# A graph layer and a routed feed-forward on one core: in the sort, 13 of 52 columns of the second word are spread by ScalarE and not by VectorE

## The chip, the cores and the metric

The kernel runs on one core of one Trainium2 chip. The metric is device time in microseconds from launch to end; the median of three runs of the kernel before is 3340.39 us. A core has five engines with instruction streams of their own: TensorE (PE in the profile; PEld is its weight load), VectorE (DVE), ScalarE (ACT), GpSimd (POOL) and SyncE (SP). They meet through semaphores: an instruction raises one when it is done, and another engine's stream waits for a value.

## The reference

There are 12500 nodes with 256 features and 212500 edges with a source, a destination and a weight.

```
x = x + segment_sum(edge_weight[:, None] * (layernorm(x) @ W)[dst], src) + b
x = x + moe(layernorm(x))     # a second norm with gamma, beta; 8 experts, the top 2 per token:
                              # y += (gelu(xn @ W1[e] + b1[e]) @ W2[e] + b2[e]) * w[e]
```

## The kernel before

The kernel has three stretches. First (0 to about 505 us) it sorts the edges into 100 lists, one for each tile of 125 nodes, and beside that it computes the layer norm and its product with W (the "features"). Then, tile by tile, GpSimd gathers feature rows by the lists (line 590), TensorE sums them with one-hot matrices and routes the tokens, and groups of tokens go through the experts. At the end the results are brought back and stored. The gather of a tile needs its finished list, so the second stretch starts when the sort has ended.

The sort packs each edge into two 32-bit words and goes through the edges in 32 rounds of 52 columns (128 edges each). A round k has 4 sub-blocks of 13 columns. On VectorE, `sort_round` (lines 753 to 798) does, in order: multiplies the prefix sums that TensorE left (line 757), compares digits for the round after (699), reduces (762), weights (705), makes the two halves of a one-hot of the tile (774, 779), a comparison with the slot number (787, `at_slot`, 52x40 values), and spreads the two words over it: `M[:, :, 0:40] = at_slot * word0` (793) and `M[:, :, 40:80] = at_slot * word1` (795). The last of these raises `s_m`.

TensorE's `sort_round` (1364 to 1378) waits for `s_m`, then for each of the 4 sub-blocks multiplies the one-hot with M in 13 matmuls (`place`, line 1337), then does the prefix sums of two rounds on (`before`, lines 1325 and 1327). ScalarE's `sort_round` (1190 to 1206) turns each placed sub-block into list addresses and a list (`lists_out`, lines 1132 to 1138), which GpSimd stores; `place` of a sub-block waits until the sub-block two before has left its bank.

In rounds 1 to 25 the features run in between, one round of 500 rows behind. On TensorE: transposes (line 1312) after sub-blocks 0 and 2, a feature product (line 1360, half 0) after sub-block 1, and the product of half 1 at the end of the round, after `before`. On ScalarE: the copy of the transposed rows (`xT0_out`, line 1178) after the lists of sub-blocks 0 and 2, the evacuation and store of the product of half 0 (`features_out`, lines 1186 and 1188) after the list of sub-block 1, then the norm of the next rows (1170), the sums of those after (1148, 1153) and their square root (1162), and last the evacuation of the product of half 1. Each stream is executed in the order written, so the next round's first instruction on ScalarE comes after that evacuation. On VectorE the statistics of half of the rows (738, 744) and the reciprocal (750, 751), which waits for the square root, are in the same round.

Of the kernel before, what the change touches and what calls it, by code (L numbers as in the profile page):

```python
# [9 lines left out]
ALU = mybir.AluOpType  # L10
ACT = mybir.ActivationFunctionType
# [65 lines left out]
def gnn_moe(nc, x, src, dst, edge_weight, gnn_W, gnn_b, gamma, beta, Wr, br, W1, b1_cols, W2, b2, out):  # L77
    P = 128
# [17 lines left out]
    BC, SUBS = 13, 4  # L96
    RC = BC * SUBS
# [14 lines left out]

    SL = 40
    MW = 2 * SL + 1
    CPT = 18
    CAP = CPT * P
    FREE = CAP - SL
# [38 lines left out]
    with ctx:  # L156
# [6 lines left out]
        def sem2(name):  # L163
# [34 lines left out]
            ((RC, SL), bf16), ((RC, HB_), bf16), ((RC, HB_), bf16), ((RC, HB_), bf16), ((RC, HB_), f32), ((RC, TILES), bf16), ((RC, TILES), bf16),  # L198
            ((RC, SL), bf16), ((RC, MW), f32), ((TA, D), f32), ((RC,), f32), ((RC,), i32), ((RC,), i32), ((RC,), i32), ((RC, 2), bf16),
            ((KD, D), f32), ((P,), bf16), ((P,), bf16), ((ROUNDS * SUBS,), f32), *[((4 * SL,), bf16)] * 4])  # L200
# [7 lines left out]
        def in_pairs(z):  # L208
            return z.rearrange("p c (h f) -> p c h f", f=2)
        M_bf = M.rearrange("p c w -> p (c w)").bitcast(bf16).rearrange("p (c w) -> p c w", c=RC)  # L210
        words_f = [w.bitcast(f32) for w in (word0, word1)]
# [17 lines left out]
         ysb) = carve(U[:, RING * 2 * D:ARENA], [  # L229
            ((3 * 2 * CPT,), i32), ((3 * 2 * CPT,), f32), ((3 * 2 * CPT,), i32), ((2 * CPT,), i32), ((2 * CPT, 2), i32), ((2 * CPT, 2), i32),  # L230
            ((2 * CPT, D), f32), ((2 * CPT, R), f32), ((4, D), f32), ((2 * KD, R), f32),
            ((NE * KD * H,), f32), ((NE * KH * D,), f32), ((NE * KH,), f32), ((KD, H), f32), ((2, D), f32), ((4, D), f32), ((KD, GT), f32),
# [5 lines left out]
                  + [onehot_rows[:, 4 * r:4 * r + 4, :] for r in range(4)])  # L238
        assert len(y_ring) == YR and 2 * OR + 8 <= 2 * CPT
        edge_wf = edge_w.bitcast(f32)  # L240
# [15 lines left out]

        s_dve, s_pool = sem("s_dve"), sem("s_pool")

        (s_ready, s_digits, s_spread, s_eq4, s_ohp, s_before, s_prod, s_word_f, s_word, s_digit_up, s_digit, s_slot_of, s_oh, s_at, s_m1, s_m, s_main, s_lists,
         s_room) = map(sem, (  # L260
             "s_ready s_digits s_spread s_eq4 s_ohp s_before s_prod s_word_f s_word s_digit_up s_digit s_slot_of s_oh s_at s_m1 s_m s_main s_lists "
             "s_room").split())
        s_list_st = [sem(f"s_list_st{s}") for s in range(LB)]

# [59 lines left out]
        def records_at(t):  # L324
            return (t % 6) * CPT

# [186 lines left out]
        def _(pool):  # L513
# [67 lines left out]
            def gather_tile(t):  # L581
# [6 lines left out]
                u = records_at(t)  # L588
                for c in range(CPT):
                    q.indirect_dma_start(  # L590
# [63 lines left out]
        def _(dve):  # L654
            v = nc.vector
# [12 lines left out]
            for w in words_f:  # L668
                v.memset(w[:, COLS:EC], 1.0)
            step(v.memset(M[:, :, 2 * SL:MW], 1.0))  # L670

# [62 lines left out]
            def stats0(i, h):  # L734

                dve.wait_ge(s_xin[h], (i - h) * 8 + 16)
                for t in range(TA, T0):
                    last = v.bn_stats(stt0[:, 6 * t:6 * t + 6], xin[h][:, t, :])
                last.then_inc(s_stat0, 1)
# [13 lines left out]
            def sort_round(k, s, first, last, feat):  # L753

                cols = bass.ds(k * RC, RC)
                dve.wait_ge(s_before, k * SUBS + SUBS)
                v.tensor_tensor(prod.rearrange("p (s c) b -> p s (c b)", s=BANKS), ps[:, 0:BANKS, 0:XW],  # L757
                                eq4[s].rearrange("p (s c) b -> p s (c b)", s=BANKS), ALU.mult).then_inc(s_prod, 1)
                if not last:
                    ranks_wanted(k + 1, 1 - s)  # L760
                dve.wait_ge(s_prod, k + 1)
                v.tensor_reduce(word_f, prod, AX.X, ALU.add).then_inc(s_word_f, 1)
                if not last:
                    ranks_weighted(k + 1, 1 - s)
                dve.wait_ge(s_word_f, k + 1)
                v.tensor_copy(word_of, word_f).then_inc(s_word, 1)
                if feat:
                    stats0(k, s)
                dve.wait_ge(s_word, k + 1)
                v.tensor_tensor(digit_up, word_of, shift[:, cols], ALU.arith_shift_right).then_inc(s_digit_up, 1)  # L770
                if not first:

                    dve.wait_ge(s_main, k * SUBS - SUBS)
                v.tensor_tensor(in_pairs(oh[s][:, 0:RC // 2, :]),
                                hi[:, bass.ds(k * RC, RC // 2), None, :].broadcast_to([P, RC // 2, TILES // 2, 2]),
                                iota_hi2[:, None, :, :].broadcast_to([P, RC // 2, TILES // 2, 2]), ALU.is_equal)
                dve.wait_ge(s_digit_up, k + 1)
                v.tensor_single_scalar(digit_of, digit_up, 63, ALU.bitwise_and).then_inc(s_digit, 1)
                v.tensor_tensor(in_pairs(oh[s][:, RC // 2:RC, :]),
                                hi[:, bass.ds(k * RC + RC // 2, RC // 2), None, :].broadcast_to([P, RC // 2, TILES // 2, 2]),  # L780
                                iota_hi2[:, None, :, :].broadcast_to([P, RC // 2, TILES // 2, 2]), ALU.is_equal).then_inc(s_oh, 1)
                dve.wait_ge(s_digit, k + 1)
                v.tensor_copy(slot_of, digit_of[:, :, None].broadcast_to([P, RC, 2])).then_inc(s_slot_of, 1)
                if feat:
                    means0(k)
                dve.wait_ge(s_slot_of, k + 1)
                v.tensor_tensor(in_pairs(at_slot), slot_no2, slot_of[:, :, None, :].broadcast_to([P, RC, SL // 2, 2]),  # L787
                                ALU.is_equal).then_inc(s_at, 1)
                dve.wait_ge(s_at, k + 1)
                if not first:  # L790

                    dve.wait_ge(s_main, k * SUBS)
                v.tensor_tensor(M[:, :, 0:SL], at_slot, words_f[0][:, cols, None].broadcast_to([P, RC, SL]),
                                ALU.mult).then_inc(s_m1, 1)
                v.tensor_tensor(M[:, :, SL:2 * SL], at_slot, words_f[1][:, cols, None].broadcast_to([P, RC, SL]),  # L795
                                ALU.mult).then_inc(s_m, 1)
                if feat:
                    scales0(k)

# [294 lines left out]
            last = len(PARTS) - 1  # L1094
# [23 lines left out]
        def _(act):  # L1118
            a = nc.scalar
# [60 lines left out]
            def features_out(m, h, first):  # L1180
# [6 lines left out]
                act.wait_ge(s_hw, m + 1)  # L1187
                act.dma_start(feat_rounds[:, bass.ds(m * 2, 2), :], hw_sb[h]).then_inc(s_hw_st[h], 16)

            def sort_round(k, par, features, normed, deviation):  # L1190

                for s in range(SUBS):
                    lists_out(k, s)
                    if features:
                        m = (k - 1) * 2 + s // 2
                        if s % 2 == 0:
                            xT0_out(m, s // 2, isinstance(k, int) and k == 1)
                        elif s == 1:
                            features_out(m, 0, isinstance(k, int) and k == 1)
                if normed:  # L1200
                    norm0(k, par, isinstance(k, int) and k == 0)
                if deviation:
                    stats0(k + 1, 1 - par)
                    std0(k + 1)
                if features:
                    features_out((k - 1) * 2 + 1, 1, isinstance(k, int) and k == 1)
# [101 lines left out]
        def _(pe):  # L1308
# [23 lines left out]
            def place(n, s, par, first):  # L1332

                if not first:
                    pe.wait_ge(s_room, n - 1)
                for c in range(BC):
                    last = mm(ps[0:TILES, 4 + s % 2, 0:2 * MW], oh[par][:, s * BC + c, :], M_bf[:, s * BC + c, :],  # L1337
                              start=(c == 0), stop=(c == BC - 1))
                last.then_inc(s_main, 1)
# [24 lines left out]
            def sort_round(k, par, first, last, features):  # L1364

                pe.wait_ge(s_oh, k + 1)
                pe.wait_ge(s_m, k + 1)
                for s in range(SUBS):
                    place(k * SUBS + s, s, par, first and s < 2)
                    if features:  # L1370
                        if s % 2 == 0:
                            transpose_x(k - 1, s // 2)
                        elif s == 1:
                            feature_product(k - 1, 0)
                if not last:
                    before(k + 2, False)
                if features:
                    feature_product(k - 1, 1)
# [178 lines left out]
```

## Time and profile before

| what | value |
|---|---|
| runs | 3334.95, 3340.39, 3341.54 us (median 3340.39) |
| the profiled execution | 3338.4 us, of which the span from first to last instruction is 3336.6 |
| busy over the whole span | PE 75%, PEld 65%, DVE 51%, ACT 25%, POOL 71% |
| mean granted TensorE clock | 0.885 of 2.4 GHz |

The shares are means over stretches with different limits: in the sort VectorE is busy nearly always, in the rest it is not. In the rows below, times are microseconds from the span's start, except durations marked as mean nanoseconds of one instruction.

### The profile page before, as it was taken

The numbers are of one execution on the slowest core, as the hardware profiler recorded it, in microseconds if no ns is written. First come the engines' busy times: TensorE is split into PE (matmuls) and PEld (weight loads), VectorE is DVE, ScalarE is ACT, GpSimd is POOL, SyncE is SP. The second block draws the span as 40 slices with busy tenths as digits, with TensorE's granted clock in tenths as the row PEclk, the third lists the DMA queues.
The fourth block names the chain that finished last, engine by engine and source line by source line (L and its number), as shares of the span: only waits on it lengthen the run. The fifth ranks groups of instructions, "written<-read, shape, count | busy, mean of one in ns | idle before, by whom it ended". The sixth has DMA issues, their size and how long they took to land.

```text
span 3336.6 us, 43785 instructions
## 1 busy us (share of the span) xinstructions
PE 2511.9 (75%) x13522; PEld 2153.4 (65%) x13522; DVE 1695.4 (51%) x4504; ACT 838.4 (25%) x1968; POOL 2357.2 (71%) x2344
## 2 busy tenths in 40 slices
PE   5888863544378784898939898499975998599895
PEld 4777762443367663777738777377864877487774
DVE  9999993334424453344533445244452445334444
ACT  4565520000022221222302222122221222123331
POOL 3454546777777777777777777777777777776776
PEclk8999986777689887999979999699997999799998
DMA  4555504444345544555535554455554555455897
GB/s 133 185 178 188 184 20 124 138 143 143 116 143 155 149 143 131 157 157 150 166 124 157 164 155 151 125 165 163 159 152 128 167 163 159 139 165 175 263 276 234
DMA packets 357081, 524.59 MB, mean 157 GB/s; under 512 B 66893, under 2 KB 282789, under 8 KB 356901
## 3 DMA queue, kind: packets, MB, share of 16 engines
q0 software_dynamic: 109696, 292.63, 30.4%
q1 hardware_dynamic: 193927, 177.88, 17.3%
q10 hardware_dynamic: 53278, 51.87, 4.6%
q8 instruction: 89, 1.46, 0.2%
q14 instruction: 91, 0.75, 0.1%
HBM read 372.91 MB, written 149.24 MB: 156 GB/s over the span
## 4 chain that ended last, share of the span: by engine, by line
POOL 55%; issue 24%; DVE 8%; PE 8%; DMA 3%; SPq 1%; ACT 1%; ACTq 0%; DVEq 0%; POOLq 0%
POOL U L590 49%; POOL expert_in L601 5%; PE ps L1485 3%; PE ps L1472 2%; DVE U L795 2%; DMA U<-expert_in 2%; PE ps L1422 1%; DVE U L787 1%; DVE U L1062 1%; PE ps L1337 1%; POOL U L629 1%; DVE U L705 1%; DVE U L757 0%; DVE U L899 0%; DMA U<-in_x 0%
## 5 line engine op out<-in xcount | busy, mean ns | idle before, releaser
L590 POOL DMA_INDIRECT U<-features,U x1800 | 1730.7, 961 | 555.6 <-issue 547.7
L1422 PE MATMUL ps<-U 128*125 128x256 f32 x3600 | 923.7, 422 | 599.3 <-DMA U<-features,U 599.3
L1422 PEld LDWEIGHTS ps<-U 128*125 128x125 f32 x3600 | 757.6, 212 | 752.4 <-DMA U<-features,U 617.9
L1485 PE MATMUL ps<-U 128*128 x2384 | 547.5, 383 | 19.5 <-ACT U L1263 18.0
L1472 PE MATMUL ps<-U 128*128 128x256 f32 x2384 | 540.2, 380 | 17.7 <-DVE U L952 15.9
L1472 PEld LDWEIGHTS ps<-U 128*128 128x128 f32 x2384 | 452.2, 190 | 82.9 <-DVE U L952 22.3
L1485 PEld LDWEIGHTS ps<-U 128*128 128x128 f32 x2384 | 443.4, 191 | 87.0 <-issue 32.5
L899 DVE TENSOR_SCALAR U<-iota_row,U 128x125 f32<-128x125 f32 x1800 | 474.0, 364 | 23.7 <-PE ps L1422 23.3
L1263 ACT ACTIVATE U<-ps,U 128x256 f32<-128x256 f32 x596 | 244.6, 471 | 957.2 <-PE ps L1472 956.6
L543 POOL DMA_INDIRECT edge_lists<-U,list_at x128 | 226.9, 1773 | 273.3 <-issue 137.8
L952 DVE COPY U<-ps 128x512 f32<-128x512 f32 x149 | 103.0, 691 | 586.2 <-PE ps L1312 583.4
L960 DVE TENSOR_TENSOR U<-ps,U 128x512 f32<-128x512 f32 x149 | 103.0, 691 | 405.1 <-PE ps L1485 405.1
L601 POOL DMA_INDIRECT expert_in<-U,slot x200 | 199.2, 996 | 75.8 <-issue 60.6
L629 POOL DMA_INDIRECT U<-expert_out,back x200 | 192.4, 962 | 65.9 <-issue 60.4
L1337 PE MATMUL ps<-U 128*100 128x162 bf16 x1664 | 156.8, 252 | 72.7 <-DVE U L795 64.0
L1337 PEld LDWEIGHTS ps<-U 128*100 128x100 bf16 x1664 | 145.8, 139 | 86.5 <-issue 82.8
L1239 ACT ACTIVATE U<-ps 128x500 f32<-128x500 f32 x50 | 29.4, 587 | 583.9 <-PE ps L1312 583.9
L1312 PE MATMUL ps<-ident,U 128*128 128x128 f32 (+1 forms) x996 | 148.7, 278 | 24.0 <-DMA U<-expert_in 16.5
L1253 ACT ACTIVATE U<-U 128x1024 f32 x149 | 158.1, 1061 | 8.5 <-issue 8.0
L1312 PEld LDWEIGHTS ps<-ident,U 128*128 128x128 f32 (+1 forms) x996 | 118.1, 146 | 45.0 <-DMA U<-expert_in 22.1
L1263 ACT ACT_TABLE_LOAD x49 | 62.9, 1283 | 310.5 <-PE ps L1472 310.5
L1327 PE MATMUL ps<-U 128*128 128x312 bf16 (+11 forms) x1536 | 139.1, 240 | 0.0
(158 smaller groups left out, 1991.6 us busy)
## 6 DMA issues: line engine op xcount, KB each, us to landing
expert_in<-zeros SPq DMA_DIRECT2D x75, 512.0 KB
U<-expert_in SPq DMA_DIRECT2D x149, 256.0 KB, 4.0
expert_out<-U ACTq DMA_DIRECT2D x149, 256.0 KB, 3.2
U<-features,U POOLq DMA_INDIRECT x1800, 2.9
U<-in_b SPq DMA_DIRECT2D x149, 128.0 KB, 3.7
residual<-U SPq DMA_DIRECT2D x50, 256.0 KB, 3.8
U<-residual SPq DMA_DIRECT2D x50, 256.0 KB, 5.5
U<-in_x SPq DMA_DIRECT2D x25, 500.0 KB
```

Of the source, the lines that this page charges most:

```text
L543: q.indirect_dma_start(out=edge_lists, out_offset=bass.IndirectOffsetOnAxis(ap=list_at[b][0:TILES, 0:1], axis=0), in_=listed[b][0:TILES, : ...
L590: q.indirect_dma_start(out=gathered[:, s * CPT + c, :], out_offset=None, in_=features[:, :], in_offset=bass.IndirectOffsetOnAxis(ap=src_ro ...
L601: q.indirect_dma_start(out=expert_in[:, :], out_offset=bass.IndirectOffsetOnAxis(ap=slot[:, 2 * j + t, k:k + 1], axis=0), in_=tok_ring[:, ...
L629: q.indirect_dma_start(out=y_ring[r][:, 2 * t + k, :], out_offset=None, in_=expert_out[0:G0[part_of(j) + 1] * GT, :], in_offset=bass.Indir ...
L899: last = v.tensor_scalar(onehot_w[:, s * CPT + c, :], iota_row[:, 0:R], row_f[:, u:u + 1], edge_wf[:, u:u + 1], ALU.is_equal, ALU.mult)
L1253: a.activation(W1g.rearrange("p k h -> p (k h)"), W1_all[:, bass.ds(e * (KD * H), KD * H)], ACT.Copy).then_inc(s_w1, 1)
L1263: a.activation(hT[:, k, :], ps[:, HB + k // 2, GT * (k % 2):GT * (k % 2) + GT], ACT.Gelu, bias=b1_all[:, bass.ds(e * KH + k, 1)]).then_inc ...
L1312: return nc.tensor.transpose(out_, in_, ident[0:n, 0:n])
L1337: last = mm(ps[0:TILES, 4 + s % 2, 0:2 * MW], oh[par][:, s * BC + c, :], M_bf[:, s * BC + c, :], start=(c == 0), stop=(c == BC - 1))
L1422: last = mm(ps[0:R, AGG + s, 0:D], onehot_w[:, s * CPT + c, :], gathered[:, s * CPT + c, :], start=(c == 0), stop=(c == CPT - 1))
L1472: last = mm(ps[:, HB + k // 2, GT * (k % 2):GT * (k % 2) + GT], W1g[:, j, k * P:(k + 1) * P], xT[:, j, :], start=(j == 0), stop=(j == KD - 1))
L1485: last = mm(ps[:, YB, j * D:(j + 1) * D], hT[:, k, j * P:(j + 1) * P], W2_all[:, bass.ds(e * (KH * D) + k * D, D)], start=(k == 0), stop=( ...
```

## The change

In each round VectorE's second multiplication (line 795) covers the first 39 columns only. For the last 13, those of sub-block 3, ScalarE executes 13 activations at the start of its round: each copies one column's 40 slot flags into M with that column's `word1` (a value per partition) as its scale. It waits for the slot flags of the round (`s_at`) and for the placements of the round before (`s_main`). A new semaphore `s_m_act` says that they are done: TensorE waits for it ahead of sub-block 3, and VectorE ahead of the next round's line 787, which overwrites `at_slot`.

```diff
+    VCOLS = RC - BC
...
                 dve.wait_ge(s_slot_of, k + 1)
+                if not first:
+                    dve.wait_ge(s_m_act, k)
                 v.tensor_tensor(in_pairs(at_slot), slot_no2, ...)
...
-                v.tensor_tensor(M[:, :, SL:2 * SL], at_slot, words_f[1][:, cols, None].broadcast_to([P, RC, SL]),
-                                ALU.mult).then_inc(s_m, 1)
+                v.tensor_tensor(M[:, 0:VCOLS, SL:2 * SL], at_slot[:, 0:VCOLS, :],
+                                words_f[1][:, bass.ds(k * RC, VCOLS), None].broadcast_to([P, VCOLS, SL]), ALU.mult).then_inc(s_m, 1)
...
+            def second_words(k):
+                act.wait_ge(s_at, k + 1)
+                if not (isinstance(k, int) and k == 0):
+                    act.wait_ge(s_main, k * SUBS)
+                for c in range(VCOLS, RC):
+                    last = a.activation(M[:, c, SL:2 * SL], at_slot[:, c, :], ACT.Copy, scale=words_f[1][:, bass.ds(k * RC + c, 1)])
+                last.then_inc(s_m_act, 1)
+
             def sort_round(k, par, features, normed, deviation):
+                second_words(k)
                 for s in range(SUBS):
                     lists_out(k, s)
...
                 pe.wait_ge(s_m, k + 1)
                 for s in range(SUBS):
+                    if s == SUBS - 1:
+                        pe.wait_ge(s_m_act, k + 1)
                     place(k * SUBS + s, s, par, first and s < 2)
```

## Rows read from the trace of the kernel before

**Rows 1.** Stages: length, busy us (instructions) of PE PEld DVE ACT POOL, PEclk, DMA share, GB/s.
```profile
250.00:300.00 50.00, 43.26 (x416) 38.05 (x414) 48.96 (x62) 29.25 (x109) 21.04 (x14) 0.97 0.59 188
...
450.00:500.00 50.00, 31.02 (x333) 28.81 (x331) 48.79 (x44) 9.76 (x56) 22.75 (x16) 0.87 0.04 11
```

**Rows 2.** VectorE in order of time: start, duration, line, operation, shapes [idle before].
```profile
239.62 1.57 DVE L757 TENSOR_TENSOR U<-ps,U 128x1352 f32<-128x1352 f32 x1 [0.23 <-issue]
...
268.79 0.17 DVE L750 RECIPROCAL small<-small 125x4 f32<-125x4 f32 x1
...
269.39 1.57 DVE L757 TENSOR_TENSOR U<-ps,U 128x1352 f32<-128x1352 f32 x1 [0.23 <-issue]
...
277.97 1.22 DVE L787 TENSOR_TENSOR U<-U 128x2080 bf16<-128x2080 bf16 x1
...
426.32 2.33 DVE L793 TENSOR_TENSOR U<-U 128x2080 f32<-128x2080 bf16 x1
428.56 2.32 DVE L795 TENSOR_TENSOR U<-U 128x2080 f32<-128x2080 bf16 x1
430.80 1.56 DVE L757 TENSOR_TENSOR U<-ps,U 128x1352 f32<-128x1352 f32 x1
...
444.91 1.55 DVE L757 TENSOR_TENSOR U<-ps,U 128x1352 f32<-128x1352 f32 x1
```

**Rows 3.** TensorE in order of time: the feature products of line 1360.
```profile
71.62 1.98 PE L1360 MATMUL ps<-U 128*125 128x256 f32 x8
...
76.22 2.00 PE L1360 MATMUL ps<-U 128*125 128x256 f32 x8 [0.34 <-ACT U L1178]
...
84.58 1.98 PE L1360 MATMUL ps<-U 128*125 128x256 f32 x8
...
266.62 1.98 PE L1360 MATMUL ps<-U 128*125 128x256 f32 x8
...
280.09 1.98 PE L1360 MATMUL ps<-U 128*125 128x256 f32 x8
...
428.09 1.98 PE L1360 MATMUL ps<-U 128*125 128x256 f32 x8
```

**Rows 4.** ScalarE in order of time, 71 to 76 us.
```profile
71.36 0.49 ACT L1153 ACTIVATE U<-U,small 125x256 f32<-125x256 f32 x1
71.76 0.18 ACT L1153 ACTIVATION_READ_ACCUMULATOR U<-U,small 125x1 f32 x1
...
73.63 0.60 ACT L1186 ACTIVATE U<-ps 125x512 f32<-125x512 f32 x1 [0.87 <-PE ps L1360]
...
75.00 0.30 ACT L1132 ACTIVATE list_at<-room,list_base 100x1 int32<-100x1 f32 x1 [0.77 <-PE ps L1337]
...
75.43 0.26 ACT L1138 ACTIVATE room<-ps,room 100x1 f32<-100x1 f32 x1
75.57 0.59 ACT L1178 ACTIVATE U<-ps 128x500 f32<-128x500 f32 x1
```

**Rows 5.** ScalarE's groups: busy us, mean ns | idle before; its register operations: ns min/median/max.
```profile
L1134 ACT ACTIVATE U<-ps 100x160 bf16<-100x160 f32 x126 | 36.5, 289 | 0.0
L1138 ACT ACTIVATE room<-ps,room 100x1 f32<-100x1 f32 x126 | 33.8, 268 | 0.0
...
L1178 ACT ACTIVATE U<-ps 128x500 f32<-128x500 f32 x50 | 29.7, 594 | 0.0
...
L1137 ACTq FUSED_REGOPS  x112: 46/46/52, 75.0 to 506.0; - x112
```

**Rows 6.** TensorE in order of time: the placements that open a round.
```profile
239.34 1.13 PE L1337 MATMUL ps<-U 128*100 128x162 bf16 x13 [1.78 <-DVE U L795]
...
254.37 1.31 PE L1337 MATMUL ps<-U 128*100 128x162 bf16 x13 [2.07 <-DVE U L795]
...
445.23 6.02 PE L1337 MATMUL ps<-U 128*100 128x162 bf16 x52 [5.35 <-DVE U L795]
```

**Rows 7.** A stage, with the columns of rows 1.
```profile
254.40:259.60 5.20, 5.20 (x36) 4.99 (x37) 5.20 (x8) 1.96 (x9) 1.58 (x2) 0.67 0.62 196
```

More of the change, by code:

```diff
@@ L257, in gnn_moe @@
         s_dve, s_pool = sem("s_dve"), sem("s_pool")
-        (s_ready, s_digits, s_spread, s_eq4, s_ohp, s_before, s_prod, s_word_f, s_word, s_digit_up, s_digit, s_slot_of, s_oh, s_at, s_m1, s_m, s_main, s_lists,
+        (s_ready, s_digits, s_spread, s_eq4, s_ohp, s_before, s_prod, s_word_f, s_word, s_digit_up, s_digit, s_slot_of, s_oh, s_at, s_m1, s_m, s_m_act, s_main, s_lists,
          s_room) = map(sem, (
-             "s_ready s_digits s_spread s_eq4 s_ohp s_before s_prod s_word_f s_word s_digit_up s_digit s_slot_of s_oh s_at s_m1 s_m s_main s_lists "
+             "s_ready s_digits s_spread s_eq4 s_ohp s_before s_prod s_word_f s_word s_digit_up s_digit s_slot_of s_oh s_at s_m1 s_m s_m_act s_main s_lists "
              "s_room").split())
```

## The prediction, made before the result

> **What bounds the kernel now.** I read the table by stage first [rows 1]. Between 250 and 300 us VectorE is busy for 48.96 us of 50, TensorE for 43.26 and ScalarE for 29.25; between 450 and 500 VectorE still has 48.79, while TensorE has 31.02 and ScalarE 9.76. So the sort, which ends near 505 us, is set by VectorE, with TensorE not far behind for as long as the layer norm and feature product run beside it. What follows the sort waits for the finished lists, so a sort that ends x us later moves the end by about x.
>
> Then I read VectorE in order of time [rows 2]. Line 757 opens a round. From 239.62 to 269.39 are two rounds, so one is 14.88 us in the stretch with features; from 430.80 to 444.91 is one of 14.11 us without them. VectorE goes from instruction to instruction. The line to be cut, 795, follows 793 after 2.24 us and hands over to line 757 after another 2.24.
>
> The views that decide, though, are TensorE's and ScalarE's order in the one place where TensorE ran without a gap for VectorE [rows 3, 4]. The feature product of half 1 (line 1360) ends at 71.62 + 1.98 = 73.60. ScalarE evacuates it (line 1186, from 73.63) and issues its store (line 1188), then makes the list of sub-block 0 (lines 1132 to 1138, from 75.00) and copies the transposed features (line 1178, to 76.16). TensorE's next feature product starts at 76.22, and its 0.34 us of idle time is put down to line 1178. From there to the end of the next feature product of half 1 (84.58 + 1.98 = 86.56) TensorE is full. So there is a ring through ScalarE and TensorE that closes in 86.56 - 73.60 = 12.96 us. It has 14.88 - 12.96 = 1.92 us of slack against VectorE's round. TensorE's usual wait for line 795 (1.78 us in one round, 2.07 in another) is this slack [rows 6].
>
> **The change part by part.**
>
> VectorE's second multiplication goes from 52 columns to 39, so 520 of 2080 elements go. From its start to its successor's are 2.24 us (428.56 to 430.80), a quarter of which is 0.56. That is the upper end, as a part of each instruction does not shrink; the shortest there, line 750, lasts 0.17 in all, so the lower end is (2.24 - 0.17) / 4 = 0.52 [rows 2]. I take 0.56; over all rounds the two ends differ by 1.3 us. Where VectorE sets the pace this is all gain: 14.88 becomes 14.32, 14.11 becomes 13.55.
>
> ScalarE gets 13 activations of 128x40 with a [128,1] scale. No row shows that shape. The nearest: line 1138 is one column with one per-partition operand, 268 ns long [rows 5], and lets its successor start 0.14 us after it (75.43 to 75.57) [rows 4]. Line 1153, 256 elements and one such operand, lets the next start after 0.40 (71.36 to 71.76) [rows 4]; ScalarE's pace is (594 - 289) / 340 = 0.90 ns per element between lines 1178 and 1134 [rows 5], so 216 elements fewer make it 0.40 - 0.19 = 0.21. From the short row, 39 elements more make 0.14 + 0.035 = 0.18. I take 0.20 each, nearer to line 1153 because both rows have one operand and that one is streaming; 13 make W = 2.6 us. The ends are 0.18 (W = 2.34) and, if they do not overlap, 0.268 + 0.035 = 0.30 (W = 3.9). Each has a scale whose address depends on the round: a register operation of 46 ns in ScalarE's sequencer [rows 5], shorter than 0.20, so hidden behind the activation before.
>
> The Trainium skill (ScalarE: Activation LUTs, What ACT_TABLE_LOAD costs) gives an activation 186 ns and 0.833 ns per element, 93 ns more for a pointer operand, and a back-to-back overlap of 93 ns. By it each costs 0.22 and W is 2.85, an estimate that would put 24 times 0.25 = 6 us on the sum below. The rows of lines 1138 and 1153 lie slightly under it.
>
> Where the 13 stand matters more than what ScalarE has free. They are the first thing in ScalarE's round, ahead of the list of sub-block 0 and behind the last round's line 1186. Queued behind them: lines 1132 to 1138, then line 1178, for which TensorE's feature product waits, and behind that product two placements, the next round's prefix sums (line 1327) and the second feature product, which ends the ring. What the 13 wait for (the slot comparison, line 787) is long past: in the round at 278 it starts at 277.97, and the feature product they are queued behind ends only at 282.07 [rows 2, 3]. So they go in full into the ring: 12.96 + 2.6 = 15.56 us, more than VectorE's 14.32 and than the 14.88 of now. VectorE's saving turns into a wait; 0.56 saved there is bought with 2.6 here.
>
> The same page (Rules for kernel authors) has multiplications on VectorE, not on ScalarE, as VectorE is faster per element. Here line 795 shows 2240 / 2080 = 1.08 ns per element against ScalarE's 0.90, so the trace does not bear it out per element; what is dear is 13 instructions for 520 elements.
>
> The added waits cost little themselves. TensorE's, ahead of sub-block 3, ends before the list of sub-block 0 is made, so long before it is reached. VectorE's, ahead of line 787, is for the round before.
>
> TensorE's clock comes on top. It will now stand idle for 0.34 + 2.6 = 2.9 us in each such round. Before, of nine rounds with 2.07 to 2.12 us of idle time five had a stretch at the lower level, of four with 1.78 to 1.81 none, and of eight with over 3.7 (445.23 is one: 52 matmuls in 6.02 us) all [rows 6]. The round at 254.37 shows what it does: granted clock 0.67 in its first 5.2 us (the mean of a stretch that lies partly at 1.2 GHz, which is 0.50, and partly at 2.4, which is 1) [rows 7], and line 1360 ends at 268.60 instead of 12.96 us after the start, so 14.23 - 12.96 = 1.27 us late [rows 3, 6]. Slack hid that; in the ring nothing does. I take the 5 in 9 of the nearest rows: 0.71 us a round. Ends: 0 and 1.27. A ring round is then 15.56 + 0.71 = 16.27 us.
>
> **The sum.** The first ring end, 73.60, comes 2 x 0.56 earlier by VectorE's first two rounds: 72.5. From there to the last one (now 428.09 + 1.98 = 430.07 [rows 3]) are 24 rings: 72.5 + 24 x 16.27 = 463.0. VectorE's round without features that started at 430.80 needs the prefix sums that TensorE does just ahead of that feature product, so it starts 1.98 us before its end, at 461.0: 30.2 later. Five VectorE rounds remain, 0.56 shorter each: -2.8. The lists are finished 27.4 us later. On the profiled execution's own 3338.4 us (a span of 3336.6 and 1.8 around it) that makes 3365.8; the median of the runs is 2.0 above it, so I say 3368.
>
> Bounds: W = 2.34 and no low clock gives a ring of 15.30 and +4.1, 3344. 0.22 each and a low clock in every round gives 17.09 and +47, 3388. Without overlap, W = 3.9 and the clock at 5 in 9 it is 17.57 and +59, 3399.
>
> **The rivals.** (a) VectorE stays the bound and all 32 rounds lose 0.56 us: -18, 3322. Against it: ScalarE's order is fixed, and for the ring to stay under 14.32 the 13 would have to take 1.36 us, 0.105 each, less than the 0.14 of a single column. For it: ScalarE is idle for 40% of this stretch, and a look at shares alone would say so. Chance 0.10. (b) No change: the ring closes at about 15.0 (W = 2.1, 0.16 each, and the clock held), where the loss of 24 rounds and the gains at both ends cancel: 3340. For it: line 1138's 0.14; against it the 40 elements. Chance 0.08. (c) The activations do not overlap or nearly every ring runs at the low clock: 3392 and above, 3399 as worked out. Chance 0.07. (d) My forecast, slower with 3347 to 3392: 0.75.
>
> A measurement of this kernel tells 0.2% (6.7 us) from no change. Slower by more: 0.82; within: 0.08; faster: 0.10. The range goes from just under the lower bound, 3343, to 3392; it leaves out (a), (c) and part of (b).
>
> **What would show it.** Right: in the stretch with features the rounds of line 757 are over 15 us apart, with VectorE waiting for the first time (for ScalarE's line of the square root, or for TensorE); the feature product of half 0 waits some 2.5 to 3 us for line 1178 in every round; the 13 start about 1.4 us after the other feature product's end and take 2.3 to 2.9; line 795 takes 1.75 us; rounds after 465 us are about 13.55. Wrong: rounds of 14.3 with TensorE still waiting for line 795, or activations 0.11 apart. If rounds are 15.5 and not 16.3, the step that failed is the clock.

## The result and the profile after

The changed kernel takes 3396.72 us (median of 4 runs) against 3337.67 us for the kernel before (median of 4): a ratio of 1.018, with a 95% interval of 1.0169 to 1.0192. The profiled execution took 3397.12 us, 58.7 more than that of before, and the first row of features is gathered at 576.06 us where it was 515.21. So the whole difference is in the sort. (Its lines are numbered higher: 757 is now 758, 793 and 795 are 797 and 799, 1178 is 1182, 1186 is 1190, 1337 is 1352, 1360 is 1375.)

The stages, with the columns of [rows 1]. They show VectorE at 38.78 us of 50 where it had 48.96, while at the end of the sort it still sets the pace:

```profile
250.00:300.00 50.00, 40.62 (x350) 35.66 (x351) 38.78 (x53) 33.61 (x136) 19.68 (x12) 0.86 0.43 136
500.00:550.00 50.00, 37.29 (x404) 33.94 (x405) 48.00 (x46) 21.96 (x112) 23.12 (x16) 0.89 0.04 11
```

VectorE in order of time, as in [rows 2]. The cut instruction takes 1.78 us, 0.54 less. Yet the rounds of line 758 are 17.05 and 18.02 us apart, and VectorE waits for TensorE ahead of line 797 and for ScalarE's square root ahead of line 751:

```profile
265.78 1.57 DVE L758 TENSOR_TENSOR U<-ps,U 128x1352 f32<-128x1352 f32 x1 [0.23 <-issue]
...
277.55 2.33 DVE L797 TENSOR_TENSOR U<-U 128x2080 f32<-128x2080 bf16 x1 [1.95 <-PE ps L1352]
279.80 1.78 DVE L799 TENSOR_TENSOR U<-U 128x1560 f32<-128x1560 bf16 x1
282.50 0.18 DVE L751 RECIPROCAL small<-small 125x4 f32<-125x4 f32 x1 [0.93 <-ACT small L1166]
...
282.83 1.57 DVE L758 TENSOR_TENSOR U<-ps,U 128x1352 f32<-128x1352 f32 x1
...
300.85 1.57 DVE L758 TENSOR_TENSOR U<-ps,U 128x1352 f32<-128x1352 f32 x1 [0.23 <-issue]
```

TensorE in the same round, as in [rows 3]. The last feature product of a round ends at 281.39 + 1.98 = 283.37. The two placements that TensorE can still do have ended 2.28 us later, and then it is idle for 3.45 us, put down to line 1182:

```profile
281.39 1.98 PE L1375 MATMUL ps<-U 128*125 128x256 f32 x8
283.21 1.09 PE L1352 MATMUL ps<-U 128*100 128x162 bf16 x13
284.14 0.59 PE L1327 MATMUL ps<-ident,U 125*128 125x125 f32 x4
284.56 1.09 PE L1352 MATMUL ps<-U 128*100 128x162 bf16 x13
289.11 3.44 PE L1375 MATMUL ps<-U 128*125 128x256 f32 x8 [3.45 <-ACT U L1182]
292.34 1.36 PE L1352 MATMUL ps<-U 128*100 128x162 bf16 x13
...
299.13 1.98 PE L1375 MATMUL ps<-U 128*125 128x256 f32 x8
```

ScalarE fills just that gap, as in [rows 4] with the 13 activations (line 1201) in between. They start 1.70 us after the product's end (1.31 in every second round), and 2.85 us pass until line 1136 starts:

```profile
283.40 0.60 ACT L1190 ACTIVATE U<-ps 125x512 f32<-125x512 f32 x1 [0.94 <-PE ps L1375]
284.17 0.27 ACTq L1192 DMA_DIRECT2D features<-U  x1
285.07 2.94 ACT L1201 ACTIVATE U<-U 128x40 f32<-128x40 bf16 x13 [1.06 <-PE ps L1352]
287.92 0.28 ACT L1136 ACTIVATE list_at<-room,list_base 100x1 int32<-100x1 f32 x1
...
288.48 0.57 ACT L1182 ACTIVATE U<-ps 128x500 f32<-128x500 f32 x1
```

So the ring closes where the prediction drew it: from 283.37 to the next such end, 299.13 + 1.98 = 301.11, are 17.74 us. Over the whole stretch it is 17.66: the first ring end is 69.32 + 1.98 = 71.30, the last 493.14 + 1.98 = 495.12 (before 430.07), and there are 24 rings between:

```profile
69.32 1.98 PE L1375 MATMUL ps<-U 128*125 128x256 f32 x8
...
493.14 1.98 PE L1375 MATMUL ps<-U 128*125 128x256 f32 x8
```

Two stretches of that round, with the columns of [rows 7], show the clock. While the feature product and the placement after the idle time run, the granted clock is 0.63; from 294 us it is 1.00:

```profile
289.10:293.70 4.60, 4.59 (x23) 3.77 (x24) 3.55 (x7) 1.12 (x5) 2.50 (x2) 0.63 0.33 112
294.00:300.00 6.00, 6.00 (x71) 5.38 (x69) 4.02 (x2) 5.87 (x23) 4.21 (x2) 1.00 0.26 65
```

This product takes 3.44 us where the one at 76.22 took 2.00 [rows 3]. In all 24 rings it takes 2.65 to 3.78 us.

### The profile page after: what moved, and what is told of

It reads as the page before. It is cut to its first block, busy times and chain, and to the rows that moved or that the text cites. A ratio compares the mean times of both kernels' runs of the same rounds, so it can differ in the third digit from the quotient of the medians.

```text
span 3395.3 us, 44637 instructions
## 1 busy us (share of the span) xinstructions
PE 2534.8 (75%) x13522; PEld 2172.6 (64%) x13522; DVE 1679.2 (49%) x4504; ACT 927.4 (27%) x2384; POOL 2342.5 (69%) x2344
## 3 DMA queue, kind: packets, MB, share of 16 engines
q1 hardware_dynamic: 193927, 177.88, 16.7%
## 4 chain that ended last, share of the span: by engine, by line
POOL 54%; issue 20%; PE 15%; DVE 4%; ACT 3%; DMA 2%; SPq 1%; ACTq 1%; POOLq 0%; DVEq 0%
POOL U L591 48%; POOL expert_in L602 5%; PE ps L1375 4%; PE ps L1502 3%; PE ps L1342 3%; PE ps L1352 2%; PE ps L1489 2%; DMA U<-expert_in 2%; PE ps L1439 1%; ACT U L1201 1%; POOL U L630 1%; DVE U L1066 1%; PE ps L1327 1%; PE ps L1340 0%; ACT U L1190 0%
## 5 line engine op out<-in xcount | busy, mean ns | idle before, releaser
L1439 PE MATMUL ps<-U 128*125 128x256 f32 x3600 | 919.9, 420 | 604.0 <-DMA U<-features,U 604.0
L1439 PEld LDWEIGHTS ps<-U 128*125 128x125 f32 x3600 | 755.1, 212 | 756.0 <-DMA U<-features,U 622.7
L1489 PE MATMUL ps<-U 128*128 128x256 f32 x2384 | 540.2, 380 | 16.7 <-DVE U L956 15.0
L544 POOL DMA_INDIRECT edge_lists<-U,list_at x128 | 211.6, 1653 | 349.5 <-ACT U L1138 181.9
L1375 PE MATMUL ps<-U 128*125 128x256 f32 x400 | 130.9, 483 | 76.7 <-ACT U L1182 76.7
L1375 PEld LDWEIGHTS ps<-U 128*125 128x125 f32 x400 | 89.3, 234 | 96.7 <-ACT U L1182 80.9
```

What stands on the lines that cost most here:

```text
L544: q.indirect_dma_start(out=edge_lists, out_offset=bass.IndirectOffsetOnAxis(ap=list_at[b][0:TILES, 0:1], axis=0), in_=listed[b][0:TILES, : ...
L1375: last = mm(ps[0:R0, 7, D * t:D * t + D], xT0[h][:, t * KD + k, :], Wg[:, k, :], start=(k == 0), stop=(k == KD - 1))
L1439: last = mm(ps[0:R, AGG + s, 0:D], onehot_w[:, s * CPT + c, :], gathered[:, s * CPT + c, :], start=(c == 0), stop=(c == CPT - 1))
L1489: last = mm(ps[:, HB + k // 2, GT * (k % 2):GT * (k % 2) + GT], W1g[:, j, k * P:(k + 1) * P], xT[:, j, :], start=(j == 0), stop=(j == KD - 1))
```

## The experiments

Ratios are to the kernel before, in runs on the same chip.

**e1_later: the activations moved behind line 1182.**

```diff
-                second_words(k)
                 for s in range(SUBS):
                     lists_out(k, s)
...
                         elif s == 1:
                             features_out(m, 0, isinstance(k, int) and k == 1)
+                    if s == 0:
+                        second_words(k)
```

> The 13 activations stand after the list of sub-block 0 and the copy of the transposed features (lines 1136 to 1142 and 1182 of the changed kernel), no longer ahead of them; nothing else differs. Theory (the loss is their place in the ring of ScalarE and TensorE): that ring is back near 13.4 us, VectorE sets the pace with rounds of 14.3, and the kernel is faster than before by up to 32 x 0.54 = 17 us (ratio about 0.995). Rival (13 activations are simply too much for ScalarE, or sharing the memory with VectorE slows both, wherever they stand): no gain, ratio 1.01 or more.

Measured: 3331.09 us, ratio 0.9981 (0.9969 to 0.9993). The loss is gone, with the same 13 activations in each round, so their place was the cause and not their number or ScalarE's load. But less than half of the expected gain came (7.7 us by the medians). Most rounds were 14.2 or 14.5 us, as expected; a few were 16 to 19. In those VectorE waited for something new, as its order of time shows (last column: idle time and releaser):

```profile
210.99 0.18 DVE L767 CAST U<-U 128x52 int32<-128x52 f32 x1
216.01 0.75 DVE L739 BATCH_NORM_STATS2 small<-U 125x6 f32<-125x256 f32 x2 [4.83 <-DMA U<-in_x]
```

Such waits for the next rows of x add up to 15.7 us in its sort, against 2.3 before. In this execution, of 3336.29 us and so one of the longer ones, they took all that was gained: the first gather is at 515.46 us, before at 515.21. SyncE's queue in the same stretch shows the load with the three zero stores of 512 KB behind it, which then took 8.97 us to issue:

```profile
203.05 0.31 SPq L373 DMA_DIRECT2D U<-in_x  x1
203.57 8.97 SPq L376 DMA_DIRECT2D expert_in<-zeros  x3
```

**e5_vector_alone: VectorE's cut, with no activations.**

```diff
+            v.memset(M[:, VCOLS:RC, SL:2 * SL], 0.0)
             step(v.memset(M[:, :, 2 * SL:MW], 1.0))
...
-                second_words(k)
```

(and the waits for `s_m_act` on VectorE and TensorE are left out)

> VectorE's cut alone: it spreads 39 columns, and the second word of the other 13 is left at zero (those edges lose their source and destination). No activations and no new waits. All theories: VectorE sets the pace, rounds 0.54 us shorter, 17 us less in the sort; the gather after it reads row 0 for a quarter of the edges, which may shift the rest a little, so the end of the sort is what counts.

Measured: 3328.40 us, 0.9974 (0.9962 to 0.9986); the first gather at 506.76, 8.5 us earlier and not 17. It also waits for x, 9.4 us in all. So shorter rounds are enough to bring this wait; whether the activations add to it (15.7 us in e1_later's trace, 9.4 in this one) is not shown.

**e3_six: 6 columns.**

```diff
-    VCOLS = RC - BC
+    VCOLS = RC - 6
```

> 6 columns and not 13 go to ScalarE. Theory: 6 x 0.22 = 1.3 us in the ring make it 14.4, under VectorE's 14.88 - 0.25 = 14.63; TensorE's waits (about 1.7 us for ScalarE, 0.2 for VectorE) are of the length at which the clock mostly held before. So VectorE sets the pace and the kernel is 0.25 x 32 = 8 us faster (0.9976); if the clock falls in every other round, the ring is 15.2 and it is up to 8 us slower (1.002). Rival (the loss goes with the number of columns): 6/13 of +1.8%, ratio 1.008.

Measured: 3331.48 us, 0.9979 (0.9969 to 0.9989): 7 us faster, with rounds of 14.49 and 14.78 us, a granted clock of 0.99 between 100 and 400 us, and TensorE waiting for VectorE again:

```profile
204.16 1.13 PE L1352 MATMUL ps<-U 128*100 128x162 bf16 x13 [1.52 <-DVE U L799]
...
206.79 2.00 PE L1375 MATMUL ps<-U 128*125 128x256 f32 x8
```

The loss does not go with the number of columns: with 6 the ring stays shorter than VectorE's round, and there is none. Numbers between 6 and 13 were not tried.

**e2_fill and e6_fill_less: the changed kernel, with TensorE kept busy while it waits.**

```diff
+                if h == 0:
+                    for _ in range(10):      # 6 in e6_fill_less
+                        mm(ps[0:R0, 7, 0:D], Wg[:, 0, 0:R0], Wg[:, 1, :], start=True, stop=True)
                 pe.wait_ge(s_xT0, i * 2 + (h + 1))
```

(and the wait for `s_hw` goes ahead of them)

> The changed kernel, with 10 matmuls more on TensorE ahead of the feature product of half 0, in the time in which it waits for ScalarE (their sums are overwritten by the product). Theory (in the changed kernel a ring is 12.96 + 2.85 us of activations + 0.1 + 1.77 us of low clock, 17.66 in all): with TensorE busy most of the wait the clock stays up, the ring is 15.9 us, and the kernel is slower than before by 18 to 24 us (ratio 1.005 to 1.007). Rival (the part over 15.9 us is not the clock, but ScalarE or the waits): a ring of 17.7 still, ratio 1.017 to 1.018.

Measured: 1.0129 (1.0112 to 1.0146), 3381.56 us. This one was mis-sized: 10 float32 matmuls are 20 in the trace and took 4.52 us, longer than the wait that they were to fill, so they set a ring of 16.7 us themselves. It says only that with a granted clock of 1.00 a ring that does all this extra work is still shorter than 17.66.

> As e2_fill, with 6 filling matmuls and not 10: a float32 matmul is two in the trace, so the 10 took 4.5 us where TensorE had 3.1 to 3.5 to wait. Theory (clock): 6 take 2.7 us, the feature product of half 0 starts as in the changed kernel, about 5.5 us after the other one's end, the granted clock is near 1.00 and the ring is 15.9 us: 18 to 24 us slower than before, 1.005 to 1.007. Rival (the rest of the loss is not the clock): ring of 17.7 us, 1.017 to 1.018.

Measured: 3360.86 us, 1.0059 (1.0044 to 1.0075). VectorE's rounds are 15.41 and 16.36 us in turn. By the ring ends, the first 71.69 + 1.98 = 73.67 and the last 451.92 + 1.98 = 453.90, a ring is 15.84. TensorE in order of time shows that the product still waits for line 1182, as it must, but takes 2.00 us:

```profile
71.69 1.98 PE L1378 MATMUL ps<-U 128*125 128x256 f32 x8
...
261.98 1.98 PE L1378 MATMUL ps<-U 128*125 128x256 f32 x8
...
266.09 2.79 PE L1374 MATMUL ps<-U 128*125 128x256 f32 x12
269.70 2.00 PE L1378 MATMUL ps<-U 128*125 128x256 f32 x8 [0.82 <-ACT U L1182]
...
278.06 1.98 PE L1378 MATMUL ps<-U 128*125 128x256 f32 x8
...
451.92 1.98 PE L1378 MATMUL ps<-U 128*125 128x256 f32 x8
```

The stretch from 100 to 400 us, in the columns of [rows 1], in the changed kernel and then in e6_fill_less:

```profile
100.00:400.00 300.00, 244.42 (x2166) 214.31 (x2165) 240.65 (x323) 199.84 (x795) 118.82 (x68) 0.89 0.48 154
```

```profile
100.00:400.00 300.00, 287.77 (x2638) 253.20 (x2635) 267.97 (x361) 221.38 (x884) 117.47 (x76) 1.00 0.53 172
```

In both kernels the product of half 0 starts 5.51 us after the other one's end, on average over the rings. From its start to the ring's end, where TensorE is never idle, are 12.15 us in the changed kernel and 10.33 in e6_fill_less. So the difference lies wholly behind the wait, in the speed of the matmuls. It is not the same in every ring: 20 of the changed kernel's 24 lose 1.4 to 1.7 us there, and four lose 2.8 to 3.0, with a granted clock of 0.50 through the first 5 us.

Useless work on TensorE makes the changed kernel about 40 us faster: against the kernel before, it is 59.0 us slower without and 19.5 with the filling. Of the loss, the low clock is 17.66 - 15.84 = 1.82 us a ring, 44 us over 24 rings by the traces.

**e4_scalar_alone: the activations without VectorE's cut.**

```diff
-                v.tensor_tensor(M[:, 0:VCOLS, SL:2 * SL], ...)
+                v.tensor_tensor(M[:, :, SL:2 * SL], at_slot, words_f[1][:, cols, None].broadcast_to([P, RC, SL]),
+                                ALU.mult).then_inc(s_m, 1)
...
-                    last = a.activation(M[:, c, SL:2 * SL], at_slot[:, c, :], ...)
+                    last = a.activation(scratch[:, c - VCOLS, :], at_slot[:, c, :], ...)
```

(and ScalarE also waits for its own activations of the round before)

> The 13 activations and their waits alone: VectorE still spreads all 52 columns of the second word, and ScalarE writes its 13 columns to a spare tile that nothing reads. Theory (the ring of ScalarE and TensorE sets the pace, VectorE's cut is worth nothing beside it): rings of 17.7 us as in the changed kernel, and only the seven rounds that VectorE sets lose their 0.54 us; some 4 us slower than the changed kernel, ratio to before 1.018 to 1.020. Rival (VectorE's part matters in the ring too): over 10 us slower than the changed kernel, 1.021 or more.

Measured: 3409.83 us, 1.0204 (1.0188 to 1.0220). That lies between the two expectations and its interval touches both. The trace decides: rounds in the middle of the stretch (106.81 to 445.91, 19 of them) are 17.85 us on average, in the changed kernel 17.76 (105.43 to 442.91), and the first gather is 5.8 us later (what else it is slower by lies behind the sort and is not explained). So within 0.1 us a ring VectorE's cut is worth nothing there, and the 0.54 us counts in the few rounds at both ends.

**e7_later_zero2 and e8_before_zero2: fewer zero stores ahead of the loads of x.** e7 is e1_later, e8 the kernel before, both with

```diff
-            ZPR = 3
+            ZPR = 2
```

> e1_later with two zero stores of 512 KB in each round of loads and not three; SyncE issues the others behind the last load. Theory (in e1_later and e5_vector_alone VectorE waits for the next rows of x, whose load queues behind the zero stores; 14 and 9 us between 100 and 400 us): without that wait all rounds are 14.2 to 14.5 us and the kernel is 15 to 20 us faster than before, ratio 0.994 to 0.9955. Rival (the wait has another cause): as e1_later, 0.998.

> The kernel before with the same change of the zero stores alone, as the other half of e7_later_zero2. Theory: before, VectorE waits for x once, 2.3 us, so 0 to 3 us faster (0.999 to 1.000). Rival (the zero stores slow the sort in another way too): as fast as e7_later_zero2.

Measured: e7 3329.36 us, 0.9967 (0.9955 to 0.9979); e8 3341.60 us, 0.9998 (0.9989 to 1.0008). In e7 VectorE never waits for x, and no round up to 414 us is longer than 14.53 us. Then one takes 20.95: SyncE issues the 31 stores left over in a row, and ScalarE waits for list stores. The first row is SyncE's queue, the second ScalarE in order of time:

```profile
370.20 71.60 SPq L376 DMA_DIRECT2D expert_in<-zeros  x31
...
418.29 0.29 ACT L1136 ACTIVATE list_at<-room,list_base 100x1 int32<-100x1 f32 x1 [7.11 <-DMA edge_lists<-U,list_at]
```

In e8 two rounds at the same place are longer too, 15.76 and 16.04 us.

**e9_later_paced and e10_before_paced: those stores one at a time.** e9 is e7 and e10 is e8, with

```diff
-            for n in range(2 * ZPR * (ROUNDS0 // 2 - 1), zeroing):
+            for j, n in enumerate(range(2 * ZPR * (ROUNDS0 // 2 - 1), zeroing)):
+                sp.wait_ge(s_room, SUBS * (ROUNDS0 - 1) + j)
                 zero_slots(n)
```

> e7_later_zero2, with the 31 zero stores that it left for the end issued one for each sub-block finished from round 24 on, and not all at once. Theory (in e7_later_zero2 the one round of 20.95 us comes from the 31 stores issued in a row, behind which the list stores crawl): that round is near 13.6 us, the kernel is 15 to 20 us faster than before, ratio 0.994 to 0.9955. Rival (that round has another cause, or what the sort gains is lost behind it): as e7_later_zero2, 0.9967.

> The kernel before with the same spreading of the zero stores alone, as the control of e9_later_paced. Theory: before waits for x once, 2.3 us, so 0 to 4 us faster (0.9988 to 1.000). Rival: as fast as e9_later_paced, so that the gain is the stores' and not the place of the activations.

Measured: e9 3322.80 us, 0.9948 (0.9935 to 0.9962); e10 3338.99 us, 0.9997 (0.9988 to 1.0006). All rounds of e9 are as VectorE alone sets them, none longer than 14.58 us, and the first gather comes at 498.76 us, 16.5 earlier than before. The stores alone bring nothing, so the gain is that of the moved work, once the loads no longer hold it up. This version beats both kernels: it is 16 us under the one before, and so some 75 under the change.

## Why the prediction was wrong: the chain of waits held, the clock's term did not

The direction and the chain of waits were as forecast: VectorE's cut (0.54 us measured, 0.56 forecast) turned into a wait, and the ring through ScalarE and TensorE became the bound. e1_later, e3_six and e4_scalar_alone each confirm it from another side. But 3397 us lie outside the range of 3343 to 3392 and the loss was 59 us and not 27, because the ring was put at 16.27 us and is 17.66. The terms of the sum:

| term | forecast | measured | over 24 rings |
|---|---|---|---|
| TensorE's low clock | 0.71 us a ring | 1.82 (e6_fill_less against the change) | +26.6 us |
| the 13 activations, W | 2.6 us | 2.85 | +6.0 us |
| rest of the ring | 12.96 us | 15.84 - 2.85 = 12.99 | +0.7 us |
| first ring end | 72.5 us | 71.30 | -1.2 us (once) |

Together 32.1 us, which is the last ring end's 495.12 against the 463.0 of the forecast.

The step that failed is the clock's, "I take the 5 in 9 of the nearest rows: 0.71 us a round", and it failed in both factors. First the frequency: the nearest rows were waits of 2.07 to 2.12 us, while the wait to come was put at 2.9. It was 3.06 to 3.49 in 22 rings, 2.55 in the first and 2.80 in the last. The rows on the other side, waits above 3.7 us, had the low level every time [rows 6]; most of the new waits lay nearer to those, and the clock fell in every ring. Then the price: the 1.27 us came from the round at 254.37, in which the stretch at 1.2 GHz fell mostly on transposes and placements. In the ring it falls on the feature product, which went from 2.00 us to 2.65 to 3.78, and often on the placement behind it (up to 1.96 us for 1.09), 1.82 on average. That the kind of matmul makes this difference is argued from these rows and not shown by a run of its own. Both factors at their upper end were in the bounds of the prediction (a low clock in every round), but at 1.27 us each that bound gave 3388, so the range was cut by the same mistake.

The smaller miss is W. An activation takes 313 ns, as the source line's view shows (minimum, median and maximum of a duration in ns). As 13 in a row take 2.94 us, the next one starts (2.94 - 0.31) / 12 = 0.22 us after it:

```profile
L1201 ACT ACTIVATE U<-U x416: 310/313/334, 38.9 to 559.2; 128x40 f32<-128x40 bf16 x139
L1201 ACTq FUSED_REGOPS  x364: 46/46/65, 72.5 to 557.8; - x182
```

The estimate from the Trainium skill (ScalarE: Activation LUTs, What ACT_TABLE_LOAD costs) was 0.22 and 2.85, and the trace agrees with both; the prediction preferred 0.20 from rows of other shapes. One of them, line 1153, does not lie under the page's terms, as the prediction says: by them 256 elements with one pointer operand take 0.49 us and let the next start after 0.40, an estimate that its rows meet [rows 4]. The register operations are hidden, as forecast.

The prediction also held line 795's 1.08 ns per element against the rule of the Trainium skill (ScalarE: Activation LUTs, Rules for kernel authors) on multiplications. The page states the speed of VectorE there for operations with a single source in bf16. Line 795 reads two sources and writes float32, so its row is no test of that rule; the forecast did not rest on it.

Of the rivals, (a), VectorE stays the bound, holds where the activations stand elsewhere, and even there only after the loads of x were given room: the plain sum of 17 us was 8 to 10 us in e1_later and e5_vector_alone. That limit was not in the prediction. Rival (c), nearly every ring at the low clock, is what happened, in the half that names the clock; its other half, activations that do not overlap, did not. Its price of 3392 us and above fits the second half only: the prediction's own sum for a low clock in every round was 3388, inside the range.

## What to carry to other kernels

Where work is moved to an engine that is idle much of the time, look at what stands behind it in that engine's order and close the ring: the same 13 activations cost 59 us ahead of a copy that TensorE waits for, and with the copy first, and room for the loads, they cost nothing (e9_later_paced). When a ring makes TensorE wait, price the wait twice, once as idle time and once for the matmuls after it at the lower clock (here 1.82 us a ring behind waits of 2.55 to 3.49), and take the matmuls that really come next. And when a bound is lifted by some per cent, check the loads that were just in time, as here a queue of zero stores ate over half of a gain that the engines had already made.

## What the runs showed that was not expected

Ten float32 matmuls stand as 20 in the trace, at about 0.23 us each (4.52 us), so a float32 count from a listing is to be halved or doubled before it is used. And TensorE with useless work finished earlier: in e6_fill_less the 6 extra matmuls a ring took 2.79 us of TensorE's time and gave back 1.82 us of a ring, about 40 us of the kernel.
